# Splitting h into bf16 parts through PSUM, and reading x again into other buffers, in a graph layer

## The diff under test

The fp32 buffer for the differences and the two VectorE subtractions go. TensorE now makes the differences in PSUM: the identity times h minus the identity times the first part, and later minus the identity times the second part, in two pairs of banks that the chunks take in turn. ScalarE makes the first part of all seven chunks (before, VectorE made three of them) and rounds the second part from PSUM; VectorE copies the third part from PSUM. The turning of the edge ids is spread between the chunks, with its output in other banks. At the end, x is read again not into the parts but into four of the edge slots and four of the gather slots, when 154 and 155 of the 156 subs are done, not after the last apply.

```diff
+IDS_AT = {1: (0, 1), 4: (2, 3), 5: (4, 5)}
+IDS_COPIED_AT = {2: (0, 1), 5: (2, 3), 6: (4, 5)}
...
+XHOMES = ((0, 12, "edges", J), (12, 40, "rows", 0), (40, 48, "edges", J + 12), (48, NT, "rows", 28))
+XG = 28 + NT - 48
+X1 = (SUBS - 2, ((0, 12), (12, 34)))
+X2 = (SUBS - 1, ((34, 40), (40, 48), (48, NT)))
...
+        minus_eye = gathered[:, 0, 0, 0:P]
...
+        def rest(c):
+
+            n = CHUNKS[c][1] - CHUNKS[c][0]
+            return count_ps[:, 2 * (c % 2):2 * (c % 2) + 2, :].rearrange("p b (t f) -> p (b t) f", f=F)[:, 0:n, :]
+
+        def ids_ps(n):
+
+            return (win_ps[:, 1, :], apply_ps, turn_ps, win_ps[:, 0, :])[n % 4]
...
-        x_again = parts[:, :, :, :].rearrange("p t a f -> p (t a f)").bitcast(FP32)
-        x_again = x_again[:, 0:NT * F].rearrange("p (t f) -> p t f", t=NT)
+        x_edges = edge_rows[:, :, :].rearrange("p k n -> p (k n)").rearrange("p (t f) -> p t f", f=F)
+        x_rows = gathered[:, 1:GSLOTS, :, :].rearrange("p k j f -> p (k j f)").bitcast(FP32)
+        x_rows = x_rows[:, 0:XG * F].rearrange("p (t f) -> p t f", f=F)
+
+        def x_again(t0, t1):
+
+            for lo, hi, view, at in XHOMES:
+                if lo <= t0 and t1 <= hi:
+                    return (x_edges if view == "edges" else x_rows)[:, at + t0 - lo:at + t1 - lo, :]
...
+            def x_loads(ranges, done):
+                for t0, t1 in ranges:
+                    if t1 < NT:
+                        sp.dma_start(x_again(t0, t1), x_tiles(x, t0, t1)).then_inc(done, 16)
+                    else:
+                        sp.dma_start(x_again(t0, NT)[0:NLAST, 0, :], x[t0 * P:N, :]).then_inc(done, 16)
...
-                sp.wait_ge(applied, STEPS)
-                sp.wait_ge(tail_gathered, 16 * TJ)
-
-
-            sp.wait_ge(h_stored, 16 * (NCH + 1))
-            half = NT // 2
-            sp.dma_start(x_again[:, 0:half, :], x_tiles(x, 0, half)).then_inc(x_back[0], 16)
-            sp.dma_start(x_again[:, half:NT - 1, :], x_tiles(x, half, NT - 1)).then_inc(x_back[1], 16)
-            sp.dma_start(x_again[0:NLAST, NT - 1, :], x[(NT - 1) * P:N, :]).then_inc(x_back[1], 16)
+                sp.wait_ge(subs_done, X1[0])
+                x_loads(X1[1], x_back[0])
+                sp.wait_ge(subs_done, X2[0])
+                x_loads(X2[1], x_back[1])
...
-                act.copy(parts[:, slice(*CHUNKS[c]), 1, :], split(c)).then_inc(mid_ready, 1)
-            def copy_ids():
+                act.copy(parts[:, slice(*CHUNKS[c]), 1, :], rest(c)).then_inc(mid_ready, 1)
+            def copy_wt():
+                act.wait_ge(eye, 2)
+                act.activation(minus_eye, ident[:, :], ACT.Copy, scale=-1.0).then_inc(minus_ready, 1)
                 act.wait_ge(wt_ps, 1)
                 act.copy(wt[:, :, :], win_ps[:, 0, 0:3 * F].rearrange("p (k f) -> p k f", k=3)).then_inc(wt_ready, 1)
-                for n, arr in enumerate((rel_t, rel_t, code_t, code_t, lo_t, lo_t)):
-                    act.wait_ge(ids_t, n + 1)
-                    o = arr[:, 0:ROWS * TPR].rearrange("p (r c) -> p c r", c=TPR)[:, (n % 2) * J:(n % 2) * J + J, :]
-                    act.copy(o, count_ps[:, n % 4, 0:J * ROWS].rearrange("p (c r) -> p c r", r=ROWS)).then_inc(ids_copied, 1)
+            def copy_ids(n):
+                act.wait_ge(ids_t, n + 1)
+                o = (rel_t, code_t, lo_t)[n // 2][:, 0:ROWS * TPR].rearrange("p (r c) -> p c r", c=TPR)[:, (n % 2) * J:(n % 2) * J + J, :]
+                act.copy(o, ids_ps(n)[:, 0:J * ROWS].rearrange("p (c r) -> p c r", r=ROWS)).then_inc(ids_copied, 1)
             root(0)
             for c in range(NCH):
                 if c + 1 < NCH:
...
                 for t in range(*CHUNKS[c]):
                     last = act.activation(h[:, t, :], h[:, t, :], ACT.Relu, bias=shift[:, t:t + 1], scale=rstd[:, t:t + 1])
                 last.then_inc(h_ready, 1)
-                if c not in HI_DVE:
-                    act.wait_ge(h_ready, c + 1)
-                    act.copy(parts[:, slice(*CHUNKS[c]), 0, :], h[:, slice(*CHUNKS[c]), :]).then_inc(hi_ready, 1)
-                if c > 0:
+                act.wait_ge(h_ready, c + 1)
+                act.copy(parts[:, slice(*CHUNKS[c]), 0, :], h[:, slice(*CHUNKS[c]), :]).then_inc(hi_ready, 1)
+                if c == 0:
+                    copy_wt()
+                else:
                     second_part(c - 1)
-                if c == IDS_AFTER:
-                    copy_ids()
+                for n in IDS_COPIED_AT.get(c, ()):
+                    copy_ids(n)
             second_part(NCH - 1)
...
-            def residue(c):
-
-                tiles = slice(*CHUNKS[c])
-                if c in HI_DVE:
-                    dve.wait_ge(h_ready, c + 1)
-                    link(dve.tensor_copy(parts[:, tiles, 0, :], h[:, tiles, :]))
-                else:
-                    dve.wait_ge(hi_ready, sum(k not in HI_DVE for k in range(c + 1)))
-                if c >= SPLITS:
-                    dve.wait_ge(parts_ready, c - SPLITS + 1)
-                dve.tensor_tensor(split(c), h[:, tiles, :], parts[:, tiles, 0, :], ALU.subtract).then_inc(res_ready, 1)
             def third_part(c):
 
-                tiles = slice(*CHUNKS[c])
-                dve.wait_ge(mid_ready, c + 1)
-                dve.tensor_tensor(parts[:, tiles, 2, :], split(c), parts[:, tiles, 1, :], ALU.subtract).then_inc(parts_ready, 1)
+                dve.wait_ge(low_ready, c + 1)
+                dve.tensor_copy(parts[:, slice(*CHUNKS[c]), 2, :], rest(c)).then_inc(parts_ready, 1)
             between = {0: (low,), 1: (floats,), 2: (high, falls_in_rows), 3: (far_rows,), 4: (far_steps,), 5: (far_tail,)}
             moments(0)
             for c in range(NCH):
...
                     f()
                 if c > 1:
                     third_part(c - 2)
-                if c > 0:
-                    residue(c - 1)
             third_part(NCH - 2)
-            residue(NCH - 1)
...
+            def rest_views(c):
+
+                t0, t1 = CHUNKS[c]
+                fours = [(a, min(a + 4, t1)) for a in range(t0, t1, 4)]
+                return [(slice(a, b), rest(c)[:, a - t0:b - t0, :]) for a, b in fours]
+
+            def residue(c):
+
+                pe.wait_ge(hi_ready, c + 1)
+                if c >= 2:
+                    pe.wait_ge(parts_ready, c - 1)
+                for tiles, o in rest_views(c):
+                    pe.matmul(o, ident[:, :], h[:, tiles, :], start=True, stop=False)
+                    last = pe.matmul(o, minus_eye, parts[:, tiles, 0, :], start=False, stop=True)
+                last.then_inc(res_ready, 1)
+
+            def less_second(c):
+
+                pe.wait_ge(mid_ready, c + 1)
+                for tiles, o in rest_views(c):
+                    last = pe.matmul(o, minus_eye, parts[:, tiles, 1, :], start=False, stop=True, skip_group_check=True)
+                last.then_inc(low_ready, 1)
+
+            def turn_ids(n):
+
+                if n < 2:
+                    pe.wait_ge(dst_rel, 1)
+                    view = rel_sub[:, n * SUB:(n + 1) * SUB].rearrange("r (p j) -> r j p", j=J)
+                else:
+                    pe.wait_ge(ids_ready, 1)
+                    at = (n % 2) * SUB
+                    view = (src_f if n < 4 else lo_f)[:, at:at + SUB].rearrange("r (j p) -> r j p", p=P)
+                if n == 3:
+                    pe.wait_ge(wt_ready, 1)
                 if n >= 4:
                     pe.wait_ge(ids_copied, n - 3)
-                for c in range(J):
-                    at = (n % 2) * J + c
-                    last = pe.transpose(ids_out(n, c), arr[:, at * P:(at + 1) * P], eye_r)
+                for j in range(J):
+                    last = pe.transpose(ids_ps(n)[:, j * ROWS:(j + 1) * ROWS], view[:, j, :], eye_r)
                 last.then_inc(ids_t, 1)
+            pe.wait_ge(minus_ready, 1)
+            for c in range(NCH):
+                residue(c)
+                if c > 0:
+                    less_second(c - 1)
+                for n in IDS_AT.get(c, ()):
+                    turn_ids(n)
             pe.wait_ge(outside_ready, 3)
+            pe.wait_ge(ids_copied, 3)
             for k in range(3):
                 last = pe.transpose(turn_ps[0:1, k * P:(k + 1) * P], outside[:, k:k + 1], ident[:, :])
             last.then_inc(flag_ps, 1)
+            less_second(NCH - 1)
+            pe.wait_ge(wt_ready, 1)
+            pe.wait_ge(ids_copied, 6)
             pe.wait_ge(wt_ready, 1)
             pe.wait_ge(ids_copied, 6)
```

More of the change, by code:

```diff
@@ L40 @@
 CH = max(t1 - t0 for t0, t1 in CHUNKS)
-HI_DVE = (3, 4, 6)
-IDS_AFTER = 5
+IDS_AT = {1: (0, 1), 4: (2, 3), 5: (4, 5)}
+IDS_COPIED_AT = {2: (0, 1), 5: (2, 3), 6: (4, 5)}
 J = 5
@@ L87 @@
 CHOTS = 5
-SPLITS = 3
 TURN = 4
@@ L106 @@
 FB = 4
+XHOMES = ((0, 12, "edges", J), (12, 40, "rows", 0), (40, 48, "edges", J + 12), (48, NT, "rows", 28))
+XG = 28 + NT - 48
+X1 = (SUBS - 2, ((0, 12), (12, 34)))
+X2 = (SUBS - 1, ((34, 40), (40, 48), (48, NT)))
```

(29 more changed lines are left out.)

## The program it belongs to

```python
# x: 6250 x 128, edge_attr: 100000 x 128, all fp32; dst is sorted
h = relu(layernorm(x))
agg_src  = segment_sum(h[src], dst, 6250)
agg_edge = segment_sum(edge_attr, dst, 6250)
out = x + relu(concatenate([h, agg_src, agg_edge], axis=1) @ W.T + b)
```

## Where the time went without the edit

| | |
|---|---|
| median of three runs | 690.62 us |
| the profiled execution | 688.7 us, span 686.9 us |
| granted TensorE clock, mean | 0.997 |
| PE busy | 575.5 us (84%) |
| GpSimd busy | 462.6 us (67%) |
| VectorE busy | 402.8 us (59%) |
| ScalarE busy | 309.2 us (45%) |
| last third part ends (line 659) | 61.5 us |
| first gather (line 430) begins | 67.0 us |
| second reading of x begins / VectorE goes on | 656.6 / 665.9 us |

### Profiler output for the unedited kernel

The page is one execution under the profiler, slowest core; times in us unless marked ns, Lnnn a source line. Parts: engine busy times, 40 slices in busy tenths (PEclk is TensorE's granted clock), DMA queues, the critical chain, the costliest instruction groups (busy, mean ns, idle before and its releaser), DMA issues.

```text
span 686.9 us, 22405 instructions
## 1 busy us (share of the span) xinstructions
PE 575.5 (84%) x7786; PEld 533.9 (78%) x7786; DVE 402.8 (59%) x1494; ACT 309.2 (45%) x440; POOL 462.6 (67%) x473
## 2 busy tenths in 40 slices
PE   1001799999899999999999999999998999999986
PEld 1001688888888888988889888898897988988886
DVE  7995455646546466466564664655746566465327
ACT  2764534535445445353454444544535435353300
POOL 7400777777777777777777777777777777777500
PEclk9999999999999999999999999999999999999999
DMA  9234665565555565555565655556656555555266
GB/s 242 53 125 165 195 168 160 172 170 162 174 160 171 155 177 172 159 166 173 167 164 170 176 178 159 172 162 177 169 158 173 172 165 169 171 159 172 67 197 178
DMA packets 79135, 113.28 MB, mean 165 GB/s; under 512 B 23575, under 2 KB 50047, under 8 KB 79019
## 3 DMA queue, kind: packets, MB, share of 16 engines
q1 hardware_dynamic: 56645, 65.85, 31.3%
q0 software_dynamic: 21904, 44.88, 24.7%
q10 hardware_dynamic: 470, 1.06, 0.6%
HBM read 103.75 MB, written 8.00 MB: 163 GB/s over the span
## 4 chain that ended last, share of the span: by engine, by line
PE 42%; POOL 16%; issue 10%; DVE 10%; ACT 9%; DMA 6%; DVEq 5%; ACTq 1%; SPq 0%; POOLq 0%
POOL gathered L430 16%; PE apply_ps L969 15%; PE win_ps L936 13%; PE count_ps L954 8%; ACT counts L525 5%; ACT counts L510 3%; PE win_ps L942 3%; DVEq L738 3%; DMA gathered<-h_table,gather_idx 2%; DVE counts L766 2%; DMA h<-x 2%; DMA parts<-x 1%; PE turn_ps L875 1%; DVE gathered L654 1%; DVE stats L562 1%
## 5 line engine op out<-in xcount | busy, mean ns | idle before, releaser
L430 POOL DMA_INDIRECT gathered<-h_table,gather_idx x455 | 440.7, 968 | 172.0 <-issue 168.1
L525 ACT CAST counts<-count_ps 128x600 f32 (+1 forms) x325 | 231.2, 712 | 316.2 <-PE count_ps L954 304.2
L969 PE MATMUL apply_ps<-counts,parts 128*128 128x140 bf16 (+1 forms) x3822 | 291.9, 215 | 18.8 <-ACT counts L525 9.5
L969 PEld LDWEIGHTS apply_ps<-counts,parts 128*128 128x128 bf16 x3822 | 244.6, 100 | 45.5 <-issue 14.7
L936 PE MATMUL win_ps<-hot,edge_rows 128*128 128x64 f32 x1560 | 252.4, 278 | 12.8 <-DMA edge_rows<-edge_attr 12.8
L936 PEld LDWEIGHTS win_ps<-hot,edge_rows 128*128 128x128 f32 x1560 | 215.7, 194 | 15.8 <-issue 13.3
L766 DVE TENSOR_TENSOR counts<-counts,count_ps 128x50 f32 x299 | 112.3, 376 | 186.5 <-ACT counts L525 170.2
L954 PE MATMUL count_ps<-hot_code,hot_lo 128*128 128x325 bf16 x650 | 146.2, 307 | 17.7 <-DVE counts L766 15.1
L733 DVE TENSOR_SCALAR hot_code<-iota_h,code_t 128x650 bf16<-128x650 f16 x325 | 131.3, 404 | 0.0
L732 DVE TENSOR_SCALAR hot_lo<-iota_h,lo_t 128x128 bf16<-128x128 f16 x325 | 84.4, 260 | 2.2 <-PE count_ps L954 2.2
L942 PE MATMUL win_ps<-hot,gathered 128*128 128x64 bf16 x1365 | 77.0, 193 | 5.6 <-DMA gathered<-h_table,gather_idx 5.6
(11 more groups left out here) (93 smaller groups left out, 200.9 us busy)
## 6 DMA issues: line engine op xcount, KB each, us to landing
edge_rows<-edge_attr SPq DMA_DIRECT2D x156, 320.0 KB
gathered<-h_table,gather_idx POOLq DMA_INDIRECT x455
h_table<-parts SPq DMA_DIRECT2D x5, 768.0 KB
out<-h SPq DMA_DIRECT2D x12, 256.0 KB
h<-x SPq DMA_DIRECT2D x5, 512.0 KB, 10.3
h_table<-parts SPq DMA_DIRECT2D x1, 576.0 KB
edge_rows<-dst ACTq DMA_DIRECT2D x1, 390.0 KB
edge_rows<-src ACTq DMA_DIRECT2D x1, 390.0 KB
```

Source lines behind the costliest of these rows:

```text
L430: pool.indirect_dma_start(gathered[:, slot, j, :], None, h_dram, bass.IndirectOffsetOnAxis(ap=gather_idx[:, g, j:j + 1], axis=0)).then_inc ...
L525: act.copy(o.rearrange("p (a q) w -> p a q w", a=2), count_ps[:, 2 * (k % 2):2 * (k % 2) + 2, 0:HALF].rearrange("p a (q w) -> p a q w", w= ...
L969: last = pe.matmul(apply_ps[:, 0:n], parts[:, m // PARTS, m % PARTS, :], counts[:, i % 2, m // PARTS, 0:n], start=m == 0, stop=m == NT * P ...
```

## A guess before measuring

The prediction took ScalarE's work in the split before the first gather as the floor, with the long middle only shifting. 4.5 us there plus 1.8 us at the end made 6.3 us saved: 684.3 us, between 680.5 and 688.0.

## Measured

Change in run time: -1.0%.

The changed kernel took 683.88 us, median of four runs (682.64 to 686.01), against 690.79 us for the kernel before on the same chip: a ratio of 0.9899, 95% interval 0.9874 to 0.9924. In the profiled executions the span went from 686.9 to 681.0 us.

The account below looks back on a forecast made before the run.

Parts of the forecast that it names:

- the sum: Whole kernel: 4.5 us from the earlier split plus 1.8 us at the end, 6.3 us saved.
- VectorE held the chain, and its subtraction and rounding leave it: Split of h before the first gather: VectorE's first difference, 8.6 us, and its rounding of h, 2.0 us, leave VectorE.
- ScalarE becomes the floor, with the split ending near 57 us: Split of h: ScalarE's work sets the length; last third part near 57 us instead of 61.5 us, 4.5 us earlier.
- the best case: Split of h: ScalarE, starting near 14.4 us, finishes its work at about 54.5 us at best, before stalls of 1 to 3 us.
- Its sum of 40 us: Split of h: ScalarE's normalising, two roundings per chunk, six id copies, square roots and small copies take some 40 us.
- TensorE's sums stay behind ScalarE: Split of h: TensorE's sums take an estimated 2.2 us per chunk against ScalarE's 5.6 us.
- The feared loop: Split of h: half-pace TensorE sums make over 7 us per chunk; split ends near 65 us, kernel about 694 us; slower 0.07.
- At the end 1.8 us are saved: After the last edge: with x there early, 49 products end at 679.6 us instead of about 681.4 us, 1.8 us saved.

## Review

### Why the prediction was right, and where its terms were wrong

The prediction was 684.3 us with a range of 680.5 to 688.0 us; 683.88 us was measured. That the sum fitted was luck, because two errors met: the split was worth 8.3 us alone, where 4.5 us were forecast, and the early reading of x, which was to save 1.8 us, cost 2.5 us alone and 3.3 us beside the new split.

**The main cause.** The kernel is faster because the split of h into bf16 parts ends 7.1 us earlier (54.4 against 61.5 us), so the table of h is stored and the first gather issued 6.3 us earlier (60.7 against 67.0 us; the last store took 4.41 us, 0.75 us more than before), and the loop follows: the last gather is issued 577.4 us after the first, and 578.1 us after it before. With the split through PSUM alone, and x read again as before, the kernel took 680.88 us against 689.23 us, a ratio of 0.9881 (0.9857 to 0.9906); the early reading of x alone, with the old split, took 691.77 us, 1.0030 (1.0014 to 1.0045).

**VectorE held the chain, and its subtraction and rounding leave it.** Right. The trace of the changed kernel has no such step: in its first 60 us VectorE waits 9.9 us for TensorE's sums, and only short pieces of the chain are its own. The change also spread ScalarE's copies of the edge ids between the chunks, and on the chain they went from 4.2 to 2.9 us. No run spreads them alone, so how much of the 7.1 us is theirs is open.

**ScalarE becomes the floor, with the split ending near 57 us.** The mechanism fits and the size was off. ScalarE lies on the chain of the changed kernel from 14.3 us to 35.5 us and again from 43.2 to 50.7 us, and the split ends at 54.4 us, which the prediction had called the best case. ScalarE was busy for 37.1 us of the 38.9 us from 14.3 to 53.2 us, where the forecast was 40 us of work and 1 to 3 us of waits. Its sum of 40 us added up durations, but ScalarE's operations overlap: two copies of ids of 0.86 and 0.91 us advance the chain by 1.45 us, and eight normalisations busy for 3.17 us by 3.08 us. That made room for the waits it had allowed. The gain of this term was 7.1 us at the split's end, not 4.5 us. ScalarE's load as the only limit is not shown: with three first parts given back to VectorE the split ended at 63.4 us, as VectorE came to them late and TensorE's sums ran slower.

**TensorE's sums stay behind ScalarE.** Mostly. At full clock the sums of eight tiles took 2.2 us, as estimated. But from 36 to 40 us the granted clock was 0.50, the lower level of 1.2 GHz, after TensorE had stood idle for 3.7 us; the sums of that chunk took 4.4 us, and ScalarE waited 1.5 us for the scales behind them. The feared loop, in which slow sums hold back VectorE's scales chunk after chunk and the kernel takes about 694 us, did not come in the changed kernel. With the three first parts given back to VectorE something near it did: three chunks' sums took 4.0 to 4.6 us each, and the kernel 694.7 us. With nine extra products on TensorE just before the loop, the clock fell only after the first four tiles of this chunk, and the split ended 1.2 us earlier, at 53.2 us.

**At the end 1.8 us are saved.** This step failed, in sign: alone, the early reading made the kernel 2.5 us slower. The stage behind the last sub, from the first product with W on, did become 1.8 us shorter in the trace, just as forecast; but 0.9 us of that came also with x read as before. What the prediction left out is what the early reading does before that: it is issued after 154 of 156 subs, when the last gathers are still to come, and shares the DMA engines with them. The tail's gathers took 7.1 us to land instead of 2.4 us. In three of the four other traces with that early reading (with the old split, with three first parts on VectorE, and with the extra products on TensorE) TensorE stood 3.1 to 5.2 us for the rows of the last sub, and the granted clock fell to 0.50, or near it, behind the wait. With the reading moved behind the last sub, and nothing else changed, the tail's gathers took 3.2 us, TensorE had no such wait, and the kernel took 680.96 us where the changed one took 684.27 us on the same chip. The two traces of the changed kernel itself do not have the wait, so that it makes up these 3.3 us is concluded from the three other kernels and not seen.

The Trainium skill has a rule for this: by "DMA: Bandwidth & Descriptors", Queues, rings and completion order, each DMA engine takes the queues that have work in turn, a packet at a time. The trace agrees in direction, with landings of 7.1 against 2.4 us; how the packets took turns is not in any view here.

**The first profiled execution of the changed kernel lost its time elsewhere.** TensorE had already lost 3.6 us near 580 us, 1.81 us of waiting for a gather and then half clock, and arrived at the last sub after its rows. So its own trace would have put the loss in the wrong place. That mid-loop loss is not tied to the change by any run: the four other traces with the same split lose at most 1.7 us there, one of them with a wait of 1.05 us for a gather at the same place.

**The clock at the start of the loop.** The granted clock was 0.50 from 60 to 90 us, after 7.7 us without work on TensorE, and the seventh sub was only 3.7 us early when the gathers were 6.3 us early. This was not in the prediction, and it cost nothing that lasted: by the 61st sub the lead was 6.8 us again, which fits a loop that the gathers, one every 1.25 us, pace. In three other traces of this split the lead there was also within 0.7 us of the gathers' head start; in a second trace of the changed kernel it was 1.8 us less, 5.5 us, and came back by the end.

### What to carry to other kernels

A load moved forward out of an idle stretch lands in a busy one: before taking its whole wait as a gain, look at which small, late transfers it will travel beside, and start it only when the last of them that the next work waits for has landed. Judge a change of two parts by each part alone: here the sum of the two looked like a forecast come true, and one part was a loss. And when engines run in step, the trace of one execution may hide a cost behind another; take a second trace before naming the place of a loss.

### What the runs showed of the hardware

An indirect gather of a few rows landed 2.4 us after its issue on quiet DMA engines and 7.0 to 7.4 us after it beside a bulk read that kept the engines at a share of about 1.0.

VectorE's fp32 subtraction of a chunk with both inputs in SBUF took 1.22 us alone, and 3.35 us in the kernel before when it was issued at 27.25 us during a subtraction on GpSimd that ended at 29.5 us. In the changed kernel the copy of a chunk from PSUM took 1.23 us at 26.49 us, across a GpSimd subtraction of 25.07 to 27.39 us. The Trainium skill, "SBUF — State Buffer", Who interferes with whom, says that a VectorE instruction with two SBUF inputs contends with a GpSimd instruction that reads SBUF, and that one with at most one SBUF input, outside the two-port modes, does not; both durations agree. A row that these two leave out: a subtraction with both inputs in SBUF that VectorE began at 26.11 us, 0.05 us ahead of GpSimd's, took 1.23 us, and it was GpSimd's that took 3.36 us, against 2.32 us in the changed kernel. So in these rows the one that began second lost the time, as far as GpSimd's spans, which are rough, can show it.

The granted clock reads 1.00 from 16 to 24 us in the changed kernel, while a product of 512 fp32 columns at 21.1 us took 1.71 us to the next one, as long as at a granted 0.50 at 37.8 us, and 0.86 us at 24.8 us. So a 1.00 early in a trace was no proof of full speed: the step between products is.
